# Two heads' scores per issue on the two row halves of TensorE, and norms written as two-source operations, in a vision-transformer kernel on one core

## The chip, the core and the metric

The kernel runs on one core of one Trainium2 chip. Its engines work side by side from their own queues: TensorE (PE in the profile, its weight loads PEld), VectorE (DVE), ScalarE (ACT), GpSimd (POOL) and the queue that issues transfers (SP). The metric is device time in microseconds of one execution, over several runs; lower is better.

## What is computed

64 images of 3x224x224 go through three parts. Each image gives 196 tokens of 192 numbers; attention has 12 heads of 16.

```python
# tokens: the image plus four shifted copies, 16x16 patches, norm, product with W
x_cat = x + four copies of x shifted by 8 pixels
t = patches(x_cat)                      # 196 tokens x 768
h = ((t - mean) * rsqrt(var + eps) * gamma + beta) @ W.T + b
# attention over the normed tokens
q, k, v = split(layernorm(h) @ qkv_weight.T)      # 12 heads of 16
q = layer_norm(q) * 16**-0.5;  k = layer_norm(k)  # over the 16 numbers of a head
h = h + (softmax(q @ k.T) @ v) @ proj_weight.T
# one of three experts per image, chosen by the mean token
h = h + w * (gelu(layernorm(h) @ W1[e] + b1[e]) @ W2[e] + b2[e])
```

## The kernel before

The program has two stages. The first runs over the 64 images and does tokens and attention; the second, from about 1550 us on, does the experts and is not touched. Nothing schedules the first stage but the order in which each engine's own instructions are written out: `step(im, ...)` exists once for each engine, and a step works on four images at once. In step n, TensorE does the scores and the weighted sum of image n (d = 0), the query, key and value products of image n+1 (d = 1), the patch product of image n+2 (d = 2) and the projection of image n-1; `finish` belongs to image n-2. Engines meet at semaphores only: `wait(engine, sem, count)`. Everything in on-chip memory is one tensor called `arena` in the profile, and the eight accumulation banks are all called `bank`, so rows are told apart by their lines.

The names that matter below:

- `scores(im, d, h)` (L1318) computes the scores of head h with two matmuls of 64 rows. Even heads lie on rows 0 to 63 and write bank `S[0]`, odd heads on rows 64 to 127 and `S[1]`. It waits for the exponential of head h-2 (`prob_ready`), which read the same bank. `exps` (L659, ScalarE) takes the exponential.
- `weigh` (L1340) multiplies probabilities by values, four heads a time; `turn_a` and `turn_y` (both L1266), `turn_o` (L1351), `turn_y2` (L1376) and `turn_qk` (L1305) are transposes; `split_product` (L1224) makes the patch, query and key, value and projection products. ScalarE's `high_a` (a copy, L616) needs `turn_a`; in ScalarE's order it stands ahead of the exponentials of heads 8 and 9, as the code below the diff shows.
- `norm_apply` (L867, VectorE) subtracts the mean and multiplies by the reciprocal root, two instructions for the two halves of the tokens. It is called twice a step, by `norm_tokens` (its result goes to `turn_y`) and by `norm_h1`.
- `norm_qk` starts with the Newton seed (L917), one integer instruction, then three Newton rounds (L923, L925, L929) between pieces of `low_x` (L845), then L935.
- GpSimd: `inverse_root` (L523, L525), three times a step, gives VectorE its reciprocal roots. Between them stand the image sums: `add_rows` (L495), `add_cols` (L505), `sum_squares` (L540, L542, L544) and `add_own` (L513). GpSimd's order in a step is roots of the tokens, roots of the normed tokens, L495, roots of image n-1, L505, L540, L542, L544, L513.

## Time and profile before

| | |
|---|---|
| time, median of 3 runs | 1917.71 us (1915.23 to 1919.89) |
| span of the profiled execution, first to last instruction | 1910.4 us |
| its instructions | 47365 |
| PE busy | 1693.9 us, 89% |
| PEld busy | 1329.8 us, 70% |
| DVE busy | 1613.5 us, 84% |
| ACT busy | 1087.9 us, 57% |
| POOL busy | 849.9 us, 44% |
| mean granted TensorE clock | 0.826 of 2.4 GHz |

The busy times are of the whole span, and the two stages differ. The chain that ended last is the list of instructions, followed back from the last, each of which released the next; "issue" in it is time in which an engine had begun nothing new and waited for nothing that the profile shows. An instruction's duration, on the other hand, includes whatever it waited for after it was started.

### The profile page before, as it was taken

The numbers are of one execution on the slowest core, as the hardware profiler recorded it, in microseconds if no ns is written. First come the engines' busy times: TensorE is split into PE (matmuls) and PEld (weight loads), VectorE is DVE, ScalarE is ACT, GpSimd is POOL, SyncE is SP. The second block draws the span as 40 slices with busy tenths as digits, with TensorE's granted clock in tenths as the row PEclk, the third lists the DMA queues.
The fourth block names the chain that finished last, engine by engine and source line by source line (L and its number), as shares of the span: only waits on it lengthen the run. The fifth ranks groups of instructions, "written<-read, shape, count | busy, mean of one in ns | idle before, by whom it ended". The sixth has DMA issues, their size and how long they took to land.

```text
span 1910.4 us, 47365 instructions
## 1 busy us (share of the span) xinstructions
PE 1693.9 (89%) x16416; PEld 1329.8 (70%) x16416; DVE 1613.5 (84%) x3756; ACT 1087.9 (57%) x2313; POOL 849.9 (44%) x785
## 2 busy tenths in 40 slices
PE   3699898988899889899889998889898879999999
PEld 3466666666666666666666666666666569999999
DVE  6688988888888898888988888988888557777777
ACT  1456656656655555555656665565557535555554
POOL 6755555555555555555555555555552100000000
PEclk7677888787877787877887778787779579999999
DMA  4312222222222222222222222222211123323322
GB/s 136 122 66 70 81 72 83 71 71 69 69 69 69 72 69 69 69 69 69 75 88 72 72 69 69 69 72 69 70 43 49 48 57 88 88 83 89 86 84 80
DMA packets 75713, 142.41 MB, mean 75 GB/s; under 512 B 10471, under 2 KB 58537, under 8 KB 75627
## 3 DMA queue, kind: packets, MB, share of 16 engines
q1 hardware_dynamic: 75660, 141.72, 23.3%
q8 instruction: 31, 0.51, 0.1%
q14 instruction: 22, 0.18, 0.0%
HBM read 109.57 MB, written 32.11 MB: 74 GB/s over the span
## 4 chain that ended last, share of the span: by engine, by line
PE 38%; DVE 34%; issue 18%; POOL 8%; ACT 1%; DMA 0%; DVEq 0%; POOLq 0%; SPq 0%; ACTq 0%
PE bank L1484 10%; PE bank L1224 10%; PE bank L1233 9%; POOL arena L525 5%; DVE arena L845 5%; DVE arena L867 4%; PE bank L1318 3%; DVE arena L935 3%; DVE arena L908 3%; DVE arena L854 3%; POOL arena L523 2%; DVE arena L888 2%; DVE arena L925 2%; PE bank L1351 2%; PE bank L1340 2%
## 5 line engine op out<-in xcount | busy, mean ns | idle before, releaser
L1224 PE MATMUL bank<-arena 128*98 128x193 f16 (+2 forms) x4608 | 658.4, 309 | 32.2 <-DVE arena L902 14.9
L1224 PEld LDWEIGHTS bank<-arena 96*98 96x98 f16 (+1 forms) x4608 | 526.0, 149 | 157.1 <-issue 35.6
L867 DVE TENSOR_SCALAR arena<-arena 98x192 f32<-98x192 f32 x256 | 433.5, 1733 | 65.3 <-POOL arena L525 65.3
L659 ACT ACTIVATE arena<-bank 98x392 f32<-98x392 f32 x768 | 364.2, 499 | 162.2 <-PE bank L1318 154.9
L523 POOL TENSOR_TENSOR arena<-arena 98x2 f32<-98x2 f32 x192 | 56.3, 293 | 652.5 <-DVE arena L879 344.0
L1318 PE MATMUL bank<-arena 64*98 64x196 f16 x1536 | 247.9, 301 | 1.6 <-ACT arena L659 1.4
L1484 PE MATMUL bank<-arena 128*98 128x192 f16 x2304 | 221.1, 246 | 0.0
L1484 PEld LDWEIGHTS bank<-arena 128*98 128x98 f16 x2304 | 198.8, 124 | 0.0
L1233 PE MATMUL bank<-arena 128*128 128x196 f16 (+1 forms) x1920 | 195.9, 249 | 2.8 <-DMA arena<-y_scratch 2.8
L1318 PEld LDWEIGHTS bank<-arena 64*98 64x98 f16 x1536 | 109.0, 137 | 123.1 <-issue 86.9
L495 POOL TENSOR_TENSOR arena<-arena 128x1260 f32<-128x1260 f32 x64 | 183.7, 2870 | 6.1 <-DMA arena<-in_own 6.1
L1340 PE MATMUL bank<-arena 98*32 98x196 f32 x3072 | 183.9, 361 | 0.6 <-ACT arena L659 0.6
L1266 PE MATMUL bank<-arena 98*96 98x98 f32 x512 | 83.6, 297 | 111.2 <-DVE arena L867 82.6
L513 POOL TENSOR_TENSOR arena<-arena 128x1176 f32<-128x1176 f32 x64 | 171.3, 2677 | 0.3
L1233 PEld LDWEIGHTS bank<-arena 128*128 128x128 f16 (+1 forms) x1920 | 166.6, 98 | 3.2 <-issue 3.0
L634 ACT ACTIVATE arena<-arena 98x768 f16<-98x768 f32 x128 | 101.1, 838 | 105.6 <-DVE arena L935 105.6
L786 ACT ACTIVATE arena<-arena 128x392 f16<-128x392 f32 x192 | 101.8, 530 | 103.7 <-PE bank L1484 103.7
L1266 PEld LDWEIGHTS bank<-arena 98*96 98x96 f32 x512 | 53.0, 147 | 134.7 <-DVE arena L867 91.7
L625 ACT ACTIVATE arena<-bank 98x384 f32<-98x384 f32 x128 | 62.8, 490 | 142.7 <-PE bank L1224 141.5
L1174 DVE SCALAR_TENSOR_TENSOR arena<-arena 128x392 f16<-128x392 f32 x192 | 103.0, 563 | 48.1 <-ACT arena L786 48.1
L525 POOL TENSOR_TENSOR arena<-arena 98x2 f32<-98x2 f32 x192 | 135.5, 706 | 15.0
L505 POOL TENSOR_TENSOR arena<-arena 128x1176 f32<-128x1176 f32 x64 | 137.3, 2145 | 0.3
(107 smaller groups left out, 2494.8 us busy)
## 6 DMA issues: line engine op xcount, KB each, us to landing
arena<-in_opposite SPq DMA_DIRECT2D x64, 675.0 KB, 4.0
arena<-in_own SPq DMA_DIRECT2D x64, 588.0 KB, 5.0
h_scratch<-arena SPq DMA_DIRECT2D x64, 147.0 KB
arena<-h_scratch SPq DMA_DIRECT2D x64, 147.0 KB
out<-arena SPq DMA_DIRECT2D x64, 147.0 KB
y_scratch<-arena SPq DMA_DIRECT2D x128, 49.0 KB, 1.9
y_scratch<-arena SPq DMA_DIRECT2D x64, 98.0 KB, 2.1
arena<-y_scratch SPq DMA_DIRECT2D x64, 98.0 KB, 2.4
```

The lines of the kernel that those rows point to most:

```text
L495: pool.tensor_tensor(row_sum, opp_x[s][:, :, 0:SIDE, :], opp_x[s][:, :, 1:OPP, :], ALU.add).then_inc(rows_added, 1)
L505: pool.tensor_tensor(xcat[s].rearrange("p c (r q) -> p (c r) q", q=SIDE), rows[:, :, 0:SIDE], rows[:, :, 1:OPP], ALU.add).then_inc(cols_ad ...
L513: pool.tensor_tensor(flat, flat, own_x[s], ALU.add).then_inc(xcat_ready, 1)
L525: pool.tensor_tensor(dst, shifted, minus_half, ALU.pow).then_inc(done, 1)
L659: act.activation(prob[h], S[h % 2][0:T, 0:2 * G], ACT.Exp, scale=HD ** 0.5 / (S_QK * S_QK)).then_inc(prob_ready[h], 1)
L867: last = dve.tensor_scalar(dst[:, j], src[:, j], mv[:, j, 0:1], rstd[:, j:j + 1], ALU.subtract, ALU.mult)
L1224: last = pe.matmul(dst, left(a, k), right(b, k)[:, cols], start=(n == 0), stop=(n == len(pairs) - 1))
L1233: last = pe.matmul(dst, left(x_half, w_half, chunk, slice(0, rows)), right(x_half, w_half, chunk, slice(0, rows)), start=(n == 0), stop=(n ...
L1266: last = pe.transpose(dst[0:KC, k * G + j * T:k * G + (j + 1) * T], src[:, j, k * KC:(k + 1) * KC], ident[0:T, 0:T])
L1318: last = pe.matmul(S[h % 2][0:T, k * G:(k + 1) * G], kT[s][rows, h // 2, k * T:(k + 1) * T], qT[s][rows, h // 2, :], start=True, stop=True)
L1340: last = pe.matmul(dst[HW * q:HW * (q + 1), 0:G], val[s][:, k, h], prob[h][:, k * G:(k + 1) * G], start=(k == 0), stop=(k == 1))
L1484: last = pe.matmul(bank[3 + 2 * s + j][0:T, 0:D], hidT[m][:, a, c * G + j * T:c * G + (j + 1) * T], w2_sel[s][:, b, 2 * m + c], start=(m = ...
```

## The change

TensorE now issues scores by pairs of heads: `scores(im, d, pair)` waits for both banks and alternates the heads, so two matmuls on different row halves stand side by side. Twelve calls a step become six, and their places in the step are new. On VectorE, `norm_apply` and the Newton seed no longer take the `tensor_scalar` form, with one tensor source and per-row or constant operands, but `scalar_tensor_tensor`, in which the second operand is a tensor: the reciprocal root repeated along the row, and a constant tensor `root_seed` that GpSimd sets once. ScalarE's order changes only in that the exponential of head 3 moves into the step before.

```diff
+            pool.memset(root_seed, float(0x5F3759DF))
...
-                    last = dve.tensor_scalar(dst[:, j], src[:, j], mv[:, j, 0:1], rstd[:, j:j + 1],
-                                             ALU.subtract, ALU.mult)
+                    last = dve.scalar_tensor_tensor(dst[:, j], src[:, j], mv[:, j, 0:1],
+                                                    rstd[:, j:j + 1].to_broadcast([T, D]),
+                                                    ALU.subtract, ALU.mult)
...
-                dve.tensor_scalar(qk_rs.bitcast(I32), qk_var.bitcast(I32), -0.5, float(0x5F3759DF),
-                                  ALU.mult, ALU.add).then_inc(qk_step[0], 1)
+                dve.scalar_tensor_tensor(qk_rs.bitcast(I32), qk_var.bitcast(I32), -0.5, root_seed,
+                                         ALU.mult, ALU.add).then_inc(qk_step[0], 1)
...
-                wait(pe, prob_ready[(h - 2) % HEADS], im.upto(d if h >= 2 else d - 1))
-                rows = slice(64 * (h % 2), 64 * (h % 2) + 64)
+                for h in (first, first + 1):
+                    wait(pe, prob_ready[(h - 2) % HEADS], im.upto(d if h >= 2 else d - 1))
                 for k in range(2):
-                    last = pe.matmul(S[h % 2][0:T, k * G:(k + 1) * G], kT[s][rows, h // 2, k * T:(k + 1) * T],
-                                     qT[s][rows, h // 2, :], start=True, stop=True)
-                last.then_inc(scores_ready[h], 1)
+                    for h in (first, first + 1):
+                        rows = slice(64 * (h % 2), 64 * (h % 2) + 64)
+                        last = pe.matmul(S[h % 2][0:T, k * G:(k + 1) * G], kT[s][rows, h // 2, k * T:(k + 1) * T],
+                                         qT[s][rows, h // 2, :], start=True, stop=True)
+                        if k == 1:
+                            last.then_inc(scores_ready[h], 1)
```

ScalarE's order around `high_a`, which stays as it is:

```python
                if project:
                    high_a(im)
                exps(im, 0, 8)
                exps(im, 0, 9)
```

TensorE in the middle of a step, from the first `weigh` to `turn_y` and the scores behind it, before the change (L1340 is `weigh`, L1318 scores, the first L1266 `turn_a`, L1305 `turn_qk`, L1224 98x192 the projection, the last L1266 `turn_y`; x2 is one head, x4 two):

```order
L1340 MATMUL bank<-arena 32x196 x8
L1318 MATMUL bank<-arena 98x196 x4
L1266 MATMUL bank<-arena 96x98 x4
L1340 MATMUL bank<-arena 32x196 x8
L1305 MATMUL bank<-arena 128x98 x12
L1318 MATMUL bank<-arena 98x196 x2
L1224 MATMUL bank<-arena 98x192 x12
L1318 MATMUL bank<-arena 98x196 x2
L1305 MATMUL bank<-arena 128x98 x12
L1318 MATMUL bank<-arena 98x196 x2
L1340 MATMUL bank<-arena 32x196 x8
L1318 MATMUL bank<-arena 98x196 x2
```

The same stretch of the changed kernel (L1348 is `weigh`, L1325 scores, L1269 `turn_a` and then `turn_y`, L1308 `turn_qk`, L1227 the projection):

```order
L1348 MATMUL bank<-arena 32x196 x8
L1269 MATMUL bank<-arena 96x98 x4
L1325 MATMUL bank<-arena 98x196 x4
L1348 MATMUL bank<-arena 32x196 x8
L1308 MATMUL bank<-arena 128x98 x12
L1227 MATMUL bank<-arena 98x192 x12
L1308 MATMUL bank<-arena 128x98 x12
L1325 MATMUL bank<-arena 98x196 x4
L1348 MATMUL bank<-arena 32x196 x8
L1269 MATMUL bank<-arena 96x98 x4
```

The scores of heads 10 and 11 were two single calls, behind `turn_qk` and behind the projection; now they are one pair directly behind `turn_a`, ahead of the second `weigh`. Heads 8 and 9 went ahead of this stretch, and heads 0 and 1 of the next image became one pair. Between `turn_a` and `turn_y` there are two groups of scores now where there were four.

VectorE from the copy of the queries to the Newton seed, before (L867 is `norm_h1`'s half of `norm_apply`, L917 the seed):

```order
L952 COPY arena<-bank 128x588 [waits scores_ready11,stack_T1]
L867 TENSOR_SCALAR arena<-arena 98x192 [waits ln2_stat2,y2T_ready]
L867 TENSOR_SCALAR arena<-arena 98x192
L963 RECIPROCAL arena<-bank 98x12 [waits aT_ready,o_tokens]
L963 RECIPROCAL arena<-bank 98x12
L967 TENSOR_TENSOR arena<-bank,arena 98x192 [waits den_inv]
L967 TENSOR_TENSOR arena<-bank,arena 98x192
L908 TENSOR_REDUCE arena<-arena 98x24 [waits qk_squared0]
L908 TENSOR_REDUCE arena<-arena 98x24 [waits qk_squared1]
L917 TENSOR_SCALAR arena<-arena 98x48 [waits qk_summed1,qk_summed0]
```

And in the changed kernel:

```order
L955 COPY arena<-bank 128x588 [waits scores_ready11,stack_T1]
L869 SCALAR_TENSOR_TENSOR arena<-arena 98x192 [waits ln2_stat2,y2T_ready]
L869 SCALAR_TENSOR_TENSOR arena<-arena 98x192
L966 RECIPROCAL arena<-bank 98x12 [waits aT_ready,o_tokens]
L966 RECIPROCAL arena<-bank 98x12
L970 TENSOR_TENSOR arena<-bank,arena 98x192 [waits den_inv]
L970 TENSOR_TENSOR arena<-bank,arena 98x192
L911 TENSOR_REDUCE arena<-arena 98x24 [waits qk_squared0]
L911 TENSOR_REDUCE arena<-arena 98x24 [waits qk_squared1]
L920 SCALAR_TENSOR_TENSOR arena<-arena 98x48 [waits qk_summed1,qk_summed0]
```

Nothing moved here; three instructions changed their form, and their waits are the same.

## Rows read from the trace of the kernel before

**Rows 1.** Source view of L980: one instruction an image; first and last start

```profile
L980 DVE SCALAR_TENSOR_TENSOR arena<-bank,arena x64: 541/544/558, 111.4 to 1538.2; 98x384 f32<-98x384 f32 x64
```

**Rows 2.** Three steps: length, busy PE, PEld, DVE, ACT, POOL, clock, DMA

```profile
707.80:732.10 24.30, 22.39 (x190) 16.59 (x188) 20.94 (x50) 13.56 (x31) 13.32 (x13) 0.72 0.20 68
732.10:755.00 22.90, 21.09 (x199) 15.57 (x195) 21.03 (x51) 14.00 (x31) 13.17 (x13) 0.78 0.22 72
...
1445.00:1462.30 17.30, 16.61 (x198) 12.53 (x194) 15.25 (x52) 12.68 (x30) 5.56 (x9) 1.00 0.09 23
```

**Rows 3.** Chain that ended last, 728 to 752: start, us, what

```profile
732.30 2.58 issue
...
737.97 3.33 issue
...
744.08 1.12 issue
```

**Rows 4.** Groups of VectorE by line: busy us, mean ns, idle before

```profile
L867 DVE TENSOR_SCALAR arena<-arena 98x192 f32<-98x192 f32 x256 | 433.5, 1733 | 65.3 <-POOL arena L525 65.3
L845 DVE SCALAR_TENSOR_TENSOR arena<-arena 128x196 f16<-128x196 f32 x366 | 129.8, 355 | 0.0
...
L917 DVE TENSOR_SCALAR arena<-arena 98x48 int32<-98x48 int32 x64 | 65.5, 1023 | 6.8
...
L923 DVE SCALAR_TENSOR_TENSOR arena<-arena 98x48 f32<-98x48 f32 x192 | 40.9, 213 | 0.3
```

**Rows 5.** Timeline 707 to 721, VectorE and GpSimd: start, us, what

```profile
707.68 2.86 POOL L495 TENSOR_TENSOR arena<-arena 128x1260 f32<-128x1260 f32 x1
707.83 3.13 DVE L867 TENSOR_SCALAR arena<-arena 98x192 f32<-98x192 f32 x2 [0.80 <-POOL arena L525]
...
713.44 2.15 POOL L505 TENSOR_TENSOR arena<-arena 128x1176 f32<-128x1176 f32 x1
713.59 4.18 DVE L867 TENSOR_SCALAR arena<-arena 98x192 f32<-98x192 f32 x2 [0.20 <-POOL arena L525]
...
715.55 1.42 POOL L540 TENSOR_TENSOR arena<-arena 128x588 f32<-128x588 f32 x1
...
717.05 0.60 POOL L542 TENSOR_TENSOR arena<-arena 128x196 f32<-128x196 f32 x1
...
718.28 2.67 POOL L513 TENSOR_TENSOR arena<-arena 128x1176 f32<-128x1176 f32 x1
...
719.72 1.27 DVE L917 TENSOR_SCALAR arena<-arena 98x48 int32<-98x48 int32 x1
```

**Rows 6.** Timeline of VectorE in a late step without L495, L505, L513

```profile
1444.46 0.67 DVE L867 TENSOR_SCALAR arena<-arena 98x192 f32<-98x192 f32 x2 [0.80 <-POOL arena L525]
```

**Rows 7.** Timelines of VectorE and GpSimd among the first images

```profile
51.68 1.82 DVE L944 SCALAR_TENSOR_TENSOR arena<-arena 98x384 f16<-98x384 f32 x2
...
53.04 3.16 POOL L495 TENSOR_TENSOR arena<-arena 128x1260 f32<-128x1260 f32 x1
...
74.46 2.69 DVE L923 SCALAR_TENSOR_TENSOR arena<-arena 98x48 f32<-98x48 f32 x1
...
74.31 2.77 POOL L513 TENSOR_TENSOR arena<-arena 128x1176 f32<-128x1176 f32 x1
```

**Rows 8.** Timeline 727 to 736 at full clock, TensorE and ScalarE

```profile
727.44 0.37 PE L1318 MATMUL bank<-arena 64*98 64x196 f16 x4
...
728.22 0.88 PE L1340 MATMUL bank<-arena 98*32 98x196 f32 x16
...
729.65 0.37 PE L1318 MATMUL bank<-arena 64*98 64x196 f16 x2
...
733.49 0.37 PE L1318 MATMUL bank<-arena 64*98 64x196 f16 x2
735.30 0.89 PE L1266 MATMUL bank<-arena 98*96 98x98 f32 x4 [1.44 <-DVE arena L867]
...
728.72 0.87 ACT L659 ACTIVATE arena<-bank 98x392 f32<-98x392 f32 x2
```

More of the change, by code:

```diff
@@ L146, in build_vit @@
         qk_t = take(T, 4 * HEADS)
+        root_seed = take(T, 4 * HEADS)
         h0 = [take(T, 2, D) for _ in range(4)]
@@ L1307, in turn_qk, with scores @@
                 last.then_inc(stack_T[r], 1)
-            def scores(im, d, h):
+            def scores(im, d, pair):
                 s = im.slot(d)
-                if h % 6 == 0:
-                    wait(pe, q_ready[h // 6], im.upto(d))
-                    wait(pe, k_ready[h // 6], im.upto(d))
-                wait(pe, prob_ready[(h - 2) % HEADS], im.upto(d if h >= 2 else d - 1))
-                rows = slice(64 * (h % 2), 64 * (h % 2) + 64)
-                for k in range(2):
-                    last = pe.matmul(S[h % 2][0:T, k * G:(k + 1) * G], kT[s][rows, h // 2, k * T:(k + 1) * T],
-                                     qT[s][rows, h // 2, :], start=True, stop=True)
-                last.then_inc(scores_ready[h], 1)
+                first = 2 * pair
+                if first % 6 == 0:
+                    wait(pe, q_ready[first // 6], im.upto(d))
+                    wait(pe, k_ready[first // 6], im.upto(d))
+                for h in (first, first + 1):
+                    wait(pe, prob_ready[(h - 2) % HEADS], im.upto(d if h >= 2 else d - 1))
+                for k in range(2):
+                    for h in (first, first + 1):
[4 more added lines that the diff above has]
+                            last.then_inc(scores_ready[h], 1)
             def weigh(im, d, g):
@@ L1393, in _ @@
             scores(zero, 0, 0)
+            turn_y(zero, 1)
             scores(zero, 0, 1)
-            turn_y(zero, 1)
-            scores(zero, 0, 2)
             def step(im, patches, prepare, project, finish):
-                scores(im, 0, 3)
-                scores(im, 0, 4)
+                scores(im, 0, 2)
                 if prepare:
@@ L1406, in step @@
                     turn_y2(im, -2)
-                scores(im, 0, 5)
+                scores(im, 0, 3)
                 if patches:
                     patches_mm(im, 2, 0)
-                scores(im, 0, 6)
-                scores(im, 0, 7)
+                scores(im, 0, 4)
                 if patches:
@@ L1414, in step @@
                 weigh(im, 0, 0)
-                scores(im, 0, 8)
-                scores(im, 0, 9)
                 if project:
                     turn_a(im)
+                scores(im, 0, 5)
                 weigh(im, 0, 1)
@@ L1421, in step @@
                     turn_qk(im, 1, 0)
-                scores(im, 0, 10)
                 if project:
                     project_mm(im)
-                scores(im, 0, 11)
                 if prepare:
@@ L1429, in step @@
                 weigh(im, 0, 2)
-                if prepare:
-                    scores(im, 1, 1)
                 if patches:
@@ L1434, in step @@
                 if prepare:
-                    scores(im, 1, 2)
+                    scores(im, 1, 1)
                 turn_o(im, 0)
```

12 lines of the change are left out of this document (6 added, 6 removed).

## The prediction

> **What bounds the kernel now.** The first stage is 64 nearly equal steps, and I read one step before the whole. The residual of an image (L980) starts first at 111.4 us and last at 1538.2 us [rows 1]; in the first 57 of the 63 distances between its starts, the mean is 23.04 us. Most are 22.9 us and six of them 24.3 or 24.4 us; rows 2 has one of each kind, side by side. The clock says nothing against this: it is 0.78 in a short step and 0.72 in a long one, so TensorE runs at 1.2 GHz for some 40 to 55% of a step and the step is still 22.9 us. TensorE is called busy for 21.1 of 22.9 us, but it is not the bound: in the late steps, in which GpSimd has no L495, L505 and L513 left to do, the same TensorE work fits in 17.3 us, at clock 1.00, with 16.6 us busy [rows 2].
>
> The chain of waits through a short step has three pieces of "issue", 2.58, 3.33 and 1.12 us, together 7.0 us [rows 3]. The timeline shows what they are [rows 5]. GpSimd starts L495 at 707.68 and ends at 710.54; VectorE starts its two L867 at 707.83 and needs 3.13 us for them, until 710.96. GpSimd does L505 and L540 from 713.44 to 716.97 and L542 from 717.05; VectorE's next two L867 take 4.18 us, until 717.77. GpSimd's L513 ends at 720.95, VectorE's L917 at 720.99. Where no such sum runs, two L867 take 0.67 us [rows 6]. So L867, with its mean of 1733 ns, and L917, with 1023 ns [rows 4], mostly wait inside the instruction for GpSimd's instruction to end. The step is one serial chain of VectorE and GpSimd, and these waits are part of it.
>
> **The two-source forms.** If the new forms did not wait, four L867 and one L917 would fall from 7.96 us a step (4 x 1.733 + 1.023) to about 1.6 us (4 x 0.355 + 0.213, from L845 and L923 [rows 4]). Everything hangs on whether they wait. Steady steps hardly answer that, since the present two-source instructions L845, L923 and L944 stand where GpSimd is idle or has just been waited for. The first images do [rows 7]. L923 has both sources in the arena and a mean of 0.213 us, but at 74.46 it took 2.69 us, until 77.15, beside an L513 that ended at 77.08. Two L944, 0.56 us each elsewhere, took 1.82 us from 51.68. And L495, 2.86 us in rows 5, took 3.16 us at 53.04 behind the second of them. Both engines held each other up, as with L867. In the new L867 source and repeated reciprocal root are both in the arena, and so are both sources of the seed. I therefore take it that they wait as before.
>
> The Trainium skill says the same in "SBUF — State Buffer", section "Who interferes with whom": a VectorE instruction with two SBUF inputs contends with a GpSimd instruction that reads SBUF. By this rule the trace agrees, with three meetings and none against. A second rule speaks against the change, in "VectorE: DVE Perf Modes", section "Why `tensor_tensor` can't do 2×_2P or 4×": a two-source instruction cannot use both read ports for one tensor, so fp32 goes at one element a cycle where `tensor_scalar` takes two. By that page and its clock of 0.96 GHz each of the 256 norms would be 0.1 us longer, 26 us of VectorE in all, an estimate beside which the sum below stands by rows.
>
> What the form costs, from rows: the old seed ended 0.04 us behind GpSimd (720.99 against 720.95) and the two-source L923, of the same 48 elements, 0.07 us (77.15 against 77.08). That is 0.03 us more for 48 elements and by the same slope 0.12 us for 192. On the chain of a step lie: `norm_tokens`, one instruction that is released by GpSimd (+0.12 us) and one free (0.355 against 0.335, +0.02); the seed (+0.03); and GpSimd itself, if a half of `norm_h1` now gets in between L505 and L540, as L944 got in ahead of L495: that cost L495 0.30 us for 384 elements, so I take 0.10 us for 192. Together 0.27 us a step. `norm_h1`'s own gain or loss is covered, because VectorE waits for L513 at the seed anyway. In 58 steps that have GpSimd's sums: **+15.7 us**. Bounds: nothing, if the slopes are noise, and 0.5 us a step, 29 us, if all four norms lie on the chain.
>
> **The pairs.** Two heads back to back already ran side by side: four matmuls take 0.37 us (727.44), as much as the two of a single head (729.65) [rows 8]. So the pair form by itself gains nothing for the three pairs that were there; what falls away is three of nine groups, 0.3 us each at full clock (from 727.44 to the next group at 727.75), 0.9 us of TensorE a step. The Trainium skill gives up to 2x for contractions of 64 rows or fewer ("TensorEngine Tiling (Array Packing)", section "Theoretical Speedup"); by that, half of the scores' time would go. By these rows it is a third.
>
> The moved pair costs more. Scores of heads 10 and 11 stand directly behind `turn_a`, and need the exponentials of heads 8 and 9, which ScalarE does behind the copy that waits for `turn_a`. In rows 8 TensorE is through with `turn_a` at 728.22 and these exponentials end at 729.59: 1.37 us in which TensorE now stands still, with the second `weigh`, `turn_qk`, the projection and `turn_y` queued behind. Before, `weigh` and `turn_qk` filled this time. Does it reach the chain? From the second `weigh` (728.22) to the last scores' end (733.86) are 5.64 us, and `turn_y` follows only at 735.30, because it waits for L867. With three groups fewer this stretch is 4.7 us; begun at 729.6 or 729.9, behind the pair, it ends at about 734.6. At full clock it is hidden by VectorE's wait, with 0.7 us to spare. At half clock it is up to twice as long and ends at 737 to 739, 2 to 4 us late; the wait for L513 at the seed (1.27 us, rows 5) swallows a part. Then TensorE sets the end of the step, as it does now in the six long ones, at 24.3 instead of 22.9 us. A pause of 1.4 us more in the middle of the step, in front of small matmuls, lets the clock fall there more often; before the one fall of rows 8's step TensorE had stood still for 1.44 us. I take 14 long steps instead of 6: 8 x 1.4 = **+11.2 us**. Bounds: six fewer (-8 us) and all of the others (51 x 1.4, +71 us).
>
> In the three late steps without GpSimd's sums nothing covers TensorE: 17.3 - 0.9 + 1.4 + about 0.5 for a wait of each following pair on two exponentials, 18.3 us, **+3 us**. The one `memset` more is at the start, 0.1 us; the second stage is the same.
>
> **Sum.** 15.7 + 11.2 + 3 = 29.9 us on a span of 1910.4 us gives 1940.3; the median of the runs is 7.3 us above the span, so 1917.7 + 29.9 = **1947.6 us**. Differences under 0.2% (3.8 us) are about what a measurement of this kernel cannot tell from none.
>
> **Rivals.** (A) As forecast, both waits stay, 1922 to 1985 us: 0.60. (B) The forms cost nothing that can be seen and the long steps stay as many or get fewer: 1912 to 1921 us, 0.17. Nearly all of it is "same". The even 22.9 us at very different clocks speak for it, since the chain hardly feels TensorE. (C) The new forms do not wait for GpSimd: faster. Then 6.3 us of a step's chain go, TensorE and ScalarE become the bound, and the step is 18.3 us at full clock: 4.7 x 58 = 275 us less. With the stand-still the clock would not stay full; TensorE's 16.6 - 0.9 = 15.7 us at the mean of 0.78 are 20.1, with 1.9 us of standing 22.0 us a step: 1.0 x 58, **1858 us**. It decides from the point that a norm beside L495 takes under 1 us. For it speaks that a repeated operand may need no second read, which no row shows; against it rows 7. 0.13. (D) The clock falls in nearly every step behind the new stand-still, and TensorE sets the pace: 51 x 1.4 + 3 = 74 us and part of the forms, about **1995 us**: 0.10. For it speaks that TensorE's slack at half clock is gone in my working.
>
> Slower holds A but for a little, and D: 0.68; same 0.16; faster 0.16 (C and the low end of B). The range that leaves C and the far side of D out is 1910 to 1985 us.
>
> **What would show it.** In the changed kernel the norm (L869) should keep a mean near 1.75 us and the seed near 1.0 us; most steps should be 23.1 to 23.3 us; scores at L1325 should be 0.37 us for four and a wait of TensorE of about 1.4 us for ScalarE's exponential should stand behind the first L1269 of a step; `turn_y` should still wait for VectorE in most steps. I am wrong if L869 has a mean near 0.4 us (C), or if the chain of a usual step runs through TensorE and the mean clock of the stage falls below 0.7 (D).

## The result and the profile after the change

The changed kernel takes 1975.76 us (median of 4 runs, 1974.22 to 1978.2) against 1917.14 us for the kernel before beside it (4 runs, 1915.23 to 1919.89): ratio 1.0305, 95% interval 1.029 to 1.0319, 58.6 us slower. The forecast was 1947.6 us, 29.9 us slower. A second measurement of the same kernel in another group of runs gave 1972.71 us and 1.0302 [1.0274, 1.0329].

First the page: span, busy times, and the chain that ended last by engine.

```profile
span 1976.4 us, 47749 instructions
...
PE 1657.5 (84%) x16416; PEld 1325.6 (67%) x16416; DVE 1573.6 (80%) x3756; ACT 1089.0 (55%) x2313; POOL 855.9 (43%) x786
...
PE 57%; DVE 18%; issue 16%; ACT 4%; POOL 3%; DMA 0%; DVEq 0%; ACTq 0%; SPq 0%; POOLq 0%
```

TensorE and VectorE are both busy for less time than before (1657.5 against 1693.9 us, 1573.6 against 1613.5 us), in a span that is 66 us longer. What grew is waiting. TensorE's part of the last chain went from 38 to 57%; before, that line was

```profile
PE 38%; DVE 34%; issue 18%; POOL 8%; ACT 1%; DMA 0%; DVEq 0%; POOLq 0%; SPq 0%; ACTq 0%
```

The residual's starts (now L983) and two steps between them answer to [rows 1] and [rows 2]; the columns are those of [rows 2].

```profile
L983 DVE SCALAR_TENSOR_TENSOR arena<-bank,arena x64: 543/545/558, 115.6 to 1602.7; 98x384 f32<-98x384 f32 x64
```

```profile
736.63:759.77 23.14, 18.42 (x172) 14.26 (x174) 20.44 (x52) 12.16 (x27) 13.13 (x12) 0.81 0.22 71
759.77:784.40 24.63, 21.83 (x210) 15.63 (x210) 18.89 (x52) 15.45 (x34) 13.33 (x12) 0.77 0.21 67
```

More than half of the steps are long now, mostly every second one. The distances between the residual's starts, read this way in every kernel, give the table on which the rest of this document leans. "Long" is a step over 23.7 us, "short" is the median of the steps up to 23.7 us, and the last column has the six distances in which the pipeline runs out (among them those without GpSimd's sums).

| kernel | first 57 steps, us | long | short, us | last six, us |
|---|---|---|---|---|
| before | 1313.3 | 6 | 22.87 | 113.6 |
| after | 1361.8 | 33 | 23.04 | 125.4 |
| forms only | 1328.4 | 8 | 23.06 | 117.0 |
| pairs only | 1353.2 | 37 | 22.87 | 125.2 |
| sixth pair later | 1318.6 | 3 | 23.04 | 113.7 |
| single heads moved | 1363.2 | 57 | none | 118.7 |
| fifth pair back | 1359.3 | 52 | 23.04 | 122.9 |
| both pauses filled | 1349.2 | 22 | 23.04 | 126.2 |
| pair later, old forms | 1312.2 | 2 | 22.89 | 113.3 |
| norm_h1's form only | 1316.3 | 7 | 22.89 | 114.2 |
| norms on ScalarE | 1232.4 | 0 | 22.24 | 122.3 |

The long steps are of two kinds. Of the changed kernel's 33, 24 take some 24.6 us at a clock of 0.77, and nine take 24.1 us at 0.86. "Pairs only" has 11 of the first kind (24.6 to 26.1 us) and 26 of the second (23.9 to 24.0 us); "single heads moved" has one and 56, "fifth pair back" one and 51. The six of the kernel before take 24.3 to 24.4 us, at 0.71.

After against before that is 48.5 us in the 57 steps, 11.8 us in the last six, 4.2 us ahead of the first residual (which the second profile of the same kernel does not repeat: there it starts at 111.1 us), and 1.5 us in the second stage.

The costliest VectorE group answers to the first of [rows 4]:

```profile
L869 DVE SCALAR_TENSOR_TENSOR arena<-arena 98x192 f32<-98x192 f32 x256 | 404.8, 1620 | 29.5 <-POOL arena L527 29.5
```

A mean of 1620 ns beside some 370 ns where nothing is in its way (two take 0.74 us, below): the norm waits inside the instruction for GpSimd as it did before. The seed has a mean of 754 ns. The timelines of VectorE and GpSimd, as [rows 5] for before (start, length):

```profile
733.44 3.27 DVE L869 SCALAR_TENSOR_TENSOR arena<-arena 98x192 f32<-98x192 f32 x2 [0.39 <-POOL arena L527]
...
739.35 4.27 DVE L869 SCALAR_TENSOR_TENSOR arena<-arena 98x192 f32<-98x192 f32 x2 [0.35 <-POOL arena L527]
...
745.58 1.20 DVE L920 SCALAR_TENSOR_TENSOR arena<-arena 98x48 int32<-98x48 int32 x1
```

```profile
733.29 2.87 POOL L497 TENSOR_TENSOR arena<-arena 128x1260 f32<-128x1260 f32 x1
...
739.20 2.15 POOL L507 TENSOR_TENSOR arena<-arena 128x1176 f32<-128x1176 f32 x1
...
742.80 0.60 POOL L544 TENSOR_TENSOR arena<-arena 128x196 f32<-128x196 f32 x1
...
744.04 2.68 POOL L515 TENSOR_TENSOR arena<-arena 128x1176 f32<-128x1176 f32 x1
```

The pair of norms beside L497 ends 0.55 us behind it (736.71 against 736.16; before, 710.96 against 710.54, 0.42 us), the pair beside L507 to L544 ends 0.22 us behind L544 (743.62 against 743.40; before, 0.12 us), and the seed 0.06 us behind L515 (746.78 against 746.72; before, 0.04 us). These are the forecast's small terms. Where no sum runs, as in [rows 6], two norms take 0.74 us now, 0.07 us more than the 0.67 us there:

```profile
1497.89 0.74 DVE L869 SCALAR_TENSOR_TENSOR arena<-arena 98x192 f32<-98x192 f32 x2
```

GpSimd itself is not held up here: from the start of L507 to that of L544 are 3.60 us, and the same stretch of [rows 5] has 3.61 us.

Now TensorE in the middle of a step, answering to [rows 8]. L1348 is `weigh`, L1269 `turn_a`, L1325 the sixth pair; the last row is the query, key and value product (L1227) of the step that follows:

```profile
749.25 0.88 PE L1348 MATMUL bank<-arena 98*32 98x196 f32 x16
751.64 0.52 PE L1269 MATMUL bank<-arena 98*96 98x98 f32 x4 [1.51 <-DVE arena L998]
753.92 0.37 PE L1325 MATMUL bank<-arena 64*98 64x196 f16 x4 [1.76 <-ACT arena L661]
754.22 1.54 PE L1348 MATMUL bank<-arena 98*32 98x196 f32 x16
...
765.08 6.00 PE L1227 MATMUL bank<-arena 96*98 96x384 f16 x24
```

TensorE stands still twice within 3.8 us, 1.51 us ahead of `turn_a` (waiting for VectorE) and 1.76 us ahead of the sixth pair (waiting for ScalarE's exponentials). Before, it did not stand still at all in front of the next scores behind `turn_a` in any of the 57 steps; now it does in all 57. In 24 of them both pauses stand, as here, and the clock is at 1.2 GHz behind the second: the granted clock is 1.00 from 740.7 to 754.1 us and 0.50 from 754.3 to 771.2 us, and the same sixteen `weigh` matmuls take 1.54 us at 754.22 and 0.88 us at 749.25. In the other 33 only the second pause stands (1.45 us in the median), and `weigh` behind it takes 0.87 or 0.88 us. VectorE's waits grew (engine, line waited for: us in total, times, longest us):

```profile
DVE arena L905 <- ACT arena L618: 56.9, 32, 2.6
DVE arena L955 <- PE bank L1308: 55.2, 64, 3.4
DVE arena L911 <- ACT arena L627: 50.7, 53, 2.8
...
DVE arena L878 <- PE bank L1261: 25.3, 36, 3.5
```

In the kernel before, the same four waits (its L902, L952, L908, L875) are

```profile
DVE arena L902 <- ACT arena L616: 28.9, 24, 3.7
DVE arena L908 <- ACT arena L625: 19.7, 20, 2.8
...
DVE arena L875 <- PE bank L1258: 10.5, 7, 3.5
...
DVE arena L952 <- PE bank L1305: 2.2, 2, 1.4
```

L955 copies the turned queries, and the norms of `norm_tokens` are queued behind it. `turn_qk` (L1308), which it waits for, is queued on TensorE behind the sixth pair and the second `weigh`. L905 needs `turn_y`, L911 the query, key and value product, and L878 the sums of the patches (L1261, which TensorE does behind the patch product). Behind the pauses of 750 to 754 us these waits are:

```profile
756.89 0.47 DVE L955 COPY arena<-bank 128x588 f16<-128x588 f16 x1 [1.45 <-PE bank L1308]
...
763.09 0.56 DVE L905 SCALAR_TENSOR_TENSOR arena<-bank,arena 96x392 f16<-96x392 f32 x1 [1.78 <-ACT arena L618]
...
769.71 0.58 DVE L911 TENSOR_REDUCE arena<-arena 98x24 f32<-98x408 f32 x1 [1.34 <-ACT arena L627]
...
775.82 0.16 DVE L878 TENSOR_SCALAR arena<-bank 98x2 f32<-98x2 f32 x1 [0.60 <-PE bank L1261]
```

Not every wait makes the step longer. The first two do not. The queries' wait is 1.4 to 1.6 us in the 24 short steps and some 0.3 us in the 33 long ones: the norm behind the copy waits for GpSimd's L497 in any case and ends 0.54 us behind it in this step, as the pair at 733.44 did with 0.55 us. The wait for `turn_y` is swallowed in the same way: the norms behind it end at 766.75 us, 0.22 us behind L544, as in the step before. The last two do count. L911 puts the seed's end 0.7 us further behind the residual than in the step before, and the late patch sums and the root that follows them add 0.8 us; together they are the 1.5 us by which this step, from 759.77 to 784.40 us, is longer. Both wait for work that TensorE did at half clock: L1227 takes 6.00 us here and 3.14 us at full clock. All 24 steps of 24.6 us are of this kind, one behind each image with two pauses.

The nine steps of 24.1 us come otherwise. There the query, key and value product ran at full clock, TensorE then stood still for 2.45 us ahead of `turn_y2`, waiting for VectorE's L970, and the patch products behind that pause ran partly at half clock, 5.5 us for the two of a step instead of 3.5 us. So L878 waits 0.8 us in these nine, and L905 and L911 do not wait. A kernel below has this in nearly every step, with its rows.

The chain (start, length, what, as in [rows 3]) runs through TensorE's queue here, at half clock, and in this stretch holds none of the "issue" pieces that [rows 3] has for the waits for GpSimd:

```profile
753.92 0.37 PE bank L1325 x4
754.29 1.47 PE bank L1348 x16
755.75 1.09 PE bank L1308 x12
756.85 1.92 PE bank L1227 x12
```

### The profile page after: what moved, and what is told of

Read it like the earlier page. It is cut to its first block, busy times and chain, and to the rows that moved or that the text cites. A ratio compares the mean times of both kernels' runs of the same rounds, so it can differ in the third digit from the quotient of the medians.

```text
span 1976.4 us, 47749 instructions
## 1 busy us (share of the span) xinstructions
PE 1657.5 (84%) x16416; PEld 1325.6 (67%) x16416; DVE 1573.6 (80%) x3756; ACT 1089.0 (55%) x2313; POOL 855.9 (43%) x786
## 4 chain that ended last, share of the span: by engine, by line
PE 57%; DVE 18%; issue 16%; ACT 4%; POOL 3%; DMA 0%; DVEq 0%; ACTq 0%; SPq 0%; POOLq 0%
PE bank L1227 19%; PE bank L1484 10%; PE bank L1236 8%; PE bank L1348 6%; PE bank L1325 4%; PE bank L1308 4%; DVE arena L869 3%; POOL arena L527 3%; DVE arena L847 2%; ACT arena L661 2%; PE bank L1359 2%; PE bank L1269 2%; DVE arena L856 2%; DVE arena L911 1%; DVE arena L938 1%
## 5 line engine op out<-in xcount | busy, mean ns | idle before, releaser
L1227 PE MATMUL bank<-arena 128*98 128x193 f16 (+2 forms) x4608 | 641.4, 305 | 16.7 <-DVE arena L847 13.1
L1227 PEld LDWEIGHTS bank<-arena 96*98 96x98 f16 (+1 forms) x4608 | 525.3, 149 | 113.2 <-issue 31.9
L869 DVE SCALAR_TENSOR_TENSOR arena<-arena 98x192 f32<-98x192 f32 x256 | 404.8, 1620 | 29.5 <-POOL arena L527 29.5
L661 ACT ACTIVATE arena<-bank 98x392 f32<-98x392 f32 x768 | 346.6, 498 | 65.4 <-PE bank L1325 64.4
L525 POOL TENSOR_TENSOR arena<-arena 98x2 f32<-98x2 f32 x192 | 54.3, 283 | 708.8 <-DVE arena L882 386.2
L1325 PE MATMUL bank<-arena 64*98 64x196 f16 x1536 | 173.8, 311 | 119.9 <-ACT arena L661 113.5
L1325 PEld LDWEIGHTS bank<-arena 64*98 64x98 f16 x1536 | 79.9, 142 | 195.8 <-ACT arena L661 125.6
L1348 PE MATMUL bank<-arena 98*32 98x196 f32 x3072 | 207.4, 397 | 0.0
L497 POOL TENSOR_TENSOR arena<-arena 128x1260 f32<-128x1260 f32 x64 | 183.5, 2867 | 7.4 <-DMA arena<-in_own 7.4
L515 POOL TENSOR_TENSOR arena<-arena 128x1176 f32<-128x1176 f32 x64 | 171.2, 2674 | 0.3
L1269 PE MATMUL bank<-arena 98*96 98x98 f32 x512 | 83.0, 295 | 82.4 <-DVE arena L998 42.9
L527 POOL TENSOR_TENSOR arena<-arena 98x2 f32<-98x2 f32 x192 | 142.8, 744 | 15.0
L1269 PEld LDWEIGHTS bank<-arena 98*96 98x96 f32 x512 | 51.7, 144 | 134.4 <-issue 80.8
L507 POOL TENSOR_TENSOR arena<-arena 128x1176 f32<-128x1176 f32 x64 | 137.3, 2145 | 0.3
L1308 PEld LDWEIGHTS bank<-arena 98*128 98x128 f16 x1536 | 97.9, 117 | 57.1 <-issue 52.1
```

The lines of the kernel that those rows point to most:

```text
L497: pool.tensor_tensor(row_sum, opp_x[s][:, :, 0:SIDE, :], opp_x[s][:, :, 1:OPP, :], ALU.add).then_inc(rows_added, 1)
L515: pool.tensor_tensor(flat, flat, own_x[s], ALU.add).then_inc(xcat_ready, 1)
L527: pool.tensor_tensor(dst, shifted, minus_half, ALU.pow).then_inc(done, 1)
L661: act.activation(prob[h], S[h % 2][0:T, 0:2 * G], ACT.Exp, scale=HD ** 0.5 / (S_QK * S_QK)).then_inc(prob_ready[h], 1)
L869: last = dve.scalar_tensor_tensor(dst[:, j], src[:, j], mv[:, j, 0:1], rstd[:, j:j + 1].to_broadcast([T, D]), ALU.subtract, ALU.mult)
L1227: last = pe.matmul(dst, left(a, k), right(b, k)[:, cols], start=(n == 0), stop=(n == len(pairs) - 1))
```

## The experiments

Each ratio compares a kernel with the kernel before on the same chip, in one of three groups of runs; before had medians of 1915.6, 1921.56 and 1917.39 us in them, so kernels of different groups are compared by ratio.

**The forms alone.** The kernel before with the two-source norms and seed, and `root_seed`.

```diff
+            pool.memset(root_seed, float(0x5F3759DF))
...
-                    last = dve.tensor_scalar(dst[:, j], src[:, j], mv[:, j, 0:1], rstd[:, j:j + 1],
-                                             ALU.subtract, ALU.mult)
+                    last = dve.scalar_tensor_tensor(dst[:, j], src[:, j], mv[:, j, 0:1],
+                                                    rstd[:, j:j + 1].to_broadcast([T, D]),
+                                                    ALU.subtract, ALU.mult)
...
-                dve.tensor_scalar(qk_rs.bitcast(I32), qk_var.bitcast(I32), -0.5, float(0x5F3759DF),
...
+                dve.scalar_tensor_tensor(qk_rs.bitcast(I32), qk_var.bitcast(I32), -0.5, root_seed,
```

> The kernel before with the two-source norms and seed alone; scores one head at a time, as before. Theory A (the new forms wait for GpSimd like the old ones and stream their 192 elements at half the pace): short steps 22.9 + 0.15 to 0.27 us, time +9 to +16 us over before, L867 still near 1.7 us. Theory B (the forms are the larger part of the 58.6 us): +30 us or more. Theory C (a wait is saved that the pairs then lose): faster than before.

Measured 1933.56 us, ratio 1.0094 [1.0079, 1.011], 18.0 us more: 2 us above the band of theory A, and far from B and C. Short steps are 23.06 us, 0.19 us longer, eight steps are long instead of six, and the last six take 3.4 us more. Its norms, like those of the changed kernel, wait for GpSimd:

```profile
L869 DVE SCALAR_TENSOR_TENSOR arena<-arena 98x192 f32<-98x192 f32 x256 | 453.9, 1812 | 65.3 <-POOL arena L527 65.3
```

**The pairs alone.** The changed kernel with `tensor_scalar` back in the norms, as shown, and in the seed.

```diff
-                    last = dve.scalar_tensor_tensor(dst[:, j], src[:, j], mv[:, j, 0:1],
-                                                    rstd[:, j:j + 1].to_broadcast([T, D]),
-                                                    ALU.subtract, ALU.mult)
+                    last = dve.tensor_scalar(dst[:, j], src[:, j], mv[:, j, 0:1], rstd[:, j:j + 1],
+                                             ALU.subtract, ALU.mult)
...
```

> The changed kernel with norms and seed back in the one-source form: pairs alone. Theory A (the stand-still of TensorE behind the turn of the attention output makes more than half of the steps long ones): +40 to +50 us over before, some 30 of 57 steps at 24.3 us and the rest at 22.9. Theory B (the forms were the larger part): +10 to +20 us.

Measured 1963.01 us, 1.0244 [1.023, 1.0258], 47.4 us more. Short steps are back at 22.87 us, and 37 are long, but only 11 of them by the way that theory A had in mind: 26 are 23.9 to 24.0 us long at a clock of 0.86. The scores and their places carry most of the loss.

**The sixth pair later.** The changed kernel, with heads 10 and 11 behind the second `weigh` and the first `turn_qk`.

```diff
                 if project:
                     turn_a(im)
-                scores(im, 0, 5)
                 weigh(im, 0, 1)
                 if prepare:
                     turn_qk(im, 1, 0)
+                scores(im, 0, 5)
                 if project:
                     project_mm(im)
```

> The changed kernel with the pair of heads 10 and 11 behind the second weighing and the first turn of queries and keys, where head 10 alone stood before. If the stand-still of 1.4 us in front of this pair is what makes the long steps, most of the loss goes: +10 to +25 us over before. If it is waiting for two banks at once (the form of the pair), the time stays near +58 us.

Measured 1926.14 us, 1.0059 [1.0043, 1.0074], 10.5 us more: one line of the order gives back 48 of the 58.6 us. Three steps are long. The pair now waits for nothing, although a pause ahead of `turn_a` is still there:

```profile
753.75 0.51 PE L1269 MATMUL bank<-arena 98*96 98x98 f32 x4 [0.85 <-DVE arena L998]
754.20 0.87 PE L1348 MATMUL bank<-arena 98*32 98x196 f32 x16
...
756.09 0.37 PE L1325 MATMUL bank<-arena 64*98 64x196 f16 x4
```

and of VectorE's late waits there is little left, the one for `turn_qk` not among them:

```profile
DVE arena L911 <- ACT arena L627: 11.1, 6, 2.8
DVE arena L905 <- ACT arena L618: 10.5, 7, 2.6
```

**Single heads at the new place.** The kernel before with heads 10 and 11 moved directly behind `turn_a`, still one by one, with nothing else changed.

```diff
                 if project:
                     turn_a(im)
+                scores(im, 0, 10)
+                scores(im, 0, 11)
                 weigh(im, 0, 1)
                 if prepare:
                     turn_qk(im, 1, 0)
-                scores(im, 0, 10)
                 if project:
                     project_mm(im)
-                scores(im, 0, 11)
```

> The kernel before with the single scores of heads 10 and 11 moved to directly behind the turn of the attention output, where the pair stands in the changed kernel; no pairs, old norms. If the place is the cause and not the pairing: +30 to +50 us. If the pairing is the cause: within 10 us of before.

Measured 1969.43 us, 1.0284 [1.0268, 1.03], 53.8 us more. The place costs this much without pairs and without the new forms. That is 4 us above the band that was expected. The steps are of the second kind: all but the first are 23.9 us, at a mean clock of 0.86, higher than the 0.80 of the same 57 steps before.

```profile
710.28:734.18 23.90, 19.38 (x193) 14.68 (x191) 20.95 (x51) 13.91 (x30) 13.33 (x12) 0.86 0.20 69
```

```profile
741.55 0.91 PE L1376 MATMUL bank<-arena 98*128 98x98 f32 x4 [2.63 <-DVE arena L967]
...
742.88 3.15 PE L1224 MATMUL bank<-arena 128*98 128x193 f16 x18
...
746.46 2.39 PE L1224 MATMUL bank<-arena 128*98 128x193 f16 x18
...
751.66 0.75 PE L1318 MATMUL bank<-arena 64*98 64x196 f16 x4 [0.97 <-ACT arena L659]
752.34 0.87 PE L1340 MATMUL bank<-arena 98*32 98x196 f32 x16
```

```profile
749.15 0.16 DVE L875 TENSOR_SCALAR arena<-bank 98x2 f32<-98x2 f32 x1 [0.61 <-PE bank L1258]
...
753.88 0.47 DVE L952 COPY arena<-bank 128x588 f16<-128x588 f16 x1 [0.50 <-PE bank L1305]
```

Behind the new pause the clock is full (0.87 us for `weigh`). L952 waits 0.50 us, but that costs nothing: the norm behind it starts 0.11 us behind GpSimd's root, as in the kernel before. What is late is the patch sums. TensorE stands still for 2.63 us ahead of `turn_y2`, the granted clock from 741.1 to 747.8 us is 0.50, the two patch products take 5.5 us instead of 3.5 us, and L875 waits for them: 43.7 us in 59 images, where it was 10.5 us in seven before.

```profile
DVE arena L875 <- PE bank L1258: 43.7, 59, 2.5
```

So here too the loss comes by the clock, at another pause than the one that the move made, and although TensorE's mean clock is higher than before. Before, in 42 of the 57 steps, the two patch products ran at full clock, and the half clock fell on the query, key and value product or on less.

**The sixth pair later, with the old forms.** The order of "the sixth pair later" and the one-source forms, of the seed too.

```diff
-                scores(im, 0, 5)
                 weigh(im, 0, 1)
                 if prepare:
                     turn_qk(im, 1, 0)
+                scores(im, 0, 5)
...
-                    last = dve.scalar_tensor_tensor(dst[:, j], src[:, j], mv[:, j, 0:1],
-                                                    rstd[:, j:j + 1].to_broadcast([T, D]),
-                                                    ALU.subtract, ALU.mult)
+                    last = dve.tensor_scalar(dst[:, j], src[:, j], mv[:, j, 0:1], rstd[:, j:j + 1],
+                                             ALU.subtract, ALU.mult)
...
```

> The pairs with the sixth pair behind the second weigh and turn_qk, and the norms and the seed in their old one-source forms. Theory (the forms cost 18 us, the place of heads 10 and 11 the rest, and the pairing alone gains about 7.5 us, the distance from the forms alone at 1933.6 to the pair placed later at 1926.1): 1915.6 - 7.5 = 1908 us, between 1904 and 1912, with nearly all steps at 22.9 us. Rival (the six long steps are all that pairing can save, or the forms and the place hide each other): 1913 to 1919 us.

Measured 1916.3 us against 1921.56 us, ratio 0.9968 [0.9952, 0.9985], 12 runs. The absolute time misses the expected band and lies in the rival's, but this chip's runs of before are some 6 us longer; the ratio has the expected 0.4% within its interval, and the rival's best case (1913 of 1915.6 us) just outside it. Pairing by itself, with the other places that the pairs have, is a small gain, and the two parts of the change that cost are the other two.

**Only norm_h1 in the new form.**

`two=True` picks the two-source form inside `norm_apply`.

```diff
-                norm_apply(h1[im.slot(-1)], y2, mv2, rstd2, ln2_stat, y2_ready, im, -1)
+                norm_apply(h1[im.slot(-1)], y2, mv2, rstd2, ln2_stat, y2_ready, im, -1, two=True)
```

> The kernel before with only the two norms of norm_h1 in the two-source form; norm_tokens and the seed keep theirs. My working had them off the chain but for 0.10 us by which a norm can hold GpSimd up: 0.1 x 58 = 6 us, 1919 to 1924 us. Rival 1 (the 18 us of the forms come from norm_tokens and the seed alone): 1913 to 1918 us. Rival 2 (they come from norm_h1 through GpSimd): 1928 to 1934 us.

Measured 1920.2 us against 1921.56 us (12 runs), ratio 1.0001 [0.9983, 1.0019]: nothing that can be seen, as rival 1 had it. Short steps are 22.89 us. My 0.10 us by which a norm would hold GpSimd up, 6 us in all, is outside the interval; the 18 us come from `norm_tokens` and the seed.

**The second pause filled.** The changed kernel with the second `weigh` issued twice, once ahead of the sixth pair. The extra one's result is overwritten, and `again` leaves out its `o_ready`.

```diff
+                if not again:
+                    last.then_inc(o_ready[g], 1)
...
                 if project:
                     turn_a(im)
+                weigh(im, 0, 1, again=True)
                 scores(im, 0, 5)
                 weigh(im, 0, 1)
```

> The changed kernel with the second weigh issued once more ahead of the sixth pair (its result is written again by the real one, nothing waits for it), so that TensorE has 16 matmuls to do, 0.8 us at full clock, in the pause behind turn_a. Theory 1 (the pause costs through the clock that falls behind it): some of the long steps become short, 1935 to 1965 us. Theory 2 (the pause costs by delaying what is queued behind the pair, at either clock): the filler neither helps nor costs much, 1970 to 1985 us.

Measured 1965.03 us (1957.97 to 1976.68), ratio 1.0216 [1.0183, 1.0249]: at the edge of theory 1's band, and as a ratio inside it. The profile does not explain a gain: its execution was the longest of the four, and has 33 long steps, as many as the changed kernel, and `weigh` behind the pair still takes 1.5 us in 24 of the 57 steps.

**Both pauses filled.** In addition the first `weigh` twice, ahead of `turn_a`.

```diff
+                weigh(im, 0, 0, again=True)
                 weigh(im, 0, 0)
                 if project:
                     turn_a(im)
+                weigh(im, 0, 1, again=True)
                 scores(im, 0, 5)
```

> The changed kernel with a weigh issued once more in each of the two pauses, ahead of turn_a and ahead of the sixth pair, 16 matmuls or 0.8 us at full clock each; their results are written again by the real ones. Theory 1 (the fall of the clock behind the pauses makes the long steps): fewer long steps, 0.5 to 1.5 per cent faster than the changed kernel on this chip. Theory 2 (the order alone delays what is queued behind): within 0.5 per cent of the changed kernel or slower, since 0.3 to 0.8 us of work is added where the pause is shorter than the filler.

Measured 1956.25 us, ratio 1.0208 [1.0183, 1.0232], against 1.0302 for the changed kernel in the same group: 0.8% faster although TensorE does 32 matmuls more an image. 22 steps are long instead of 30 or 33, 17 of them above 24.2 us instead of 23 or 24, and the clock of the 57 steps is 0.86 instead of 0.78 or 0.79. The pauses are shorter but not gone:

```profile
287.88 0.51 PE L1269 MATMUL bank<-arena 98*96 98x98 f32 x4 [0.68 <-DVE arena L998]
...
290.17 0.37 PE L1325 MATMUL bank<-arena 64*98 64x196 f16 x4 [0.97 <-ACT arena L661]
290.46 0.87 PE L1348 MATMUL bank<-arena 98*32 98x196 f32 x16
```

Here `weigh` behind the pair takes 0.87 us, as in 42 of the 57 steps; in 15 it takes 1.5 us, against 24 and 26 in the two profiles of the changed kernel. The filler can only delay the queue (the queries' waits are 69.4 us in all, against 55.2 and 59.6 us), so I put these 16 us down to the clock. The pauses are not gone, so its share of the loss may well be larger.

**The fifth pair back.** The changed kernel with heads 8 and 9 between the first `weigh` and `turn_a`, as before.

```diff
-                scores(im, 0, 4)
                 if patches:
                     patches_mm(im, 2, 1)
                 weigh(im, 0, 0)
+                scores(im, 0, 4)
```

> The changed kernel with the fifth pair (heads 8, 9) back between the first weigh and turn_a, where the two heads stood before; the sixth pair stays behind turn_a. Theory 1 (the stand-still in front of the sixth pair is enough by itself, as the single heads moved there showed with +54 us, whatever stands ahead of turn_a): 1955 to 1976 us. Theory 2 (it takes the wait of turn_a with nothing ahead of it as well): 1925 to 1945 us.

Measured 1972.47 us, 1.0302 [1.0277, 1.0328], against 1972.71 us for the changed kernel in the same group. Where heads 8 and 9 stand changes the pattern (52 steps over 23.7 us, nearly all 23.9, instead of 23.0 and 24.6 by turns) and not the time, as theory 1 had it.

**The changed kernel again**, the measure for that group.

> The changed kernel once more, as the measure for the other runs of this chip: 1.029 to 1.032 times the kernel before. If the kernel with one filled pause was really faster than it, this stands again above the 1.0216 measured there; if that was the scatter of its chip, this comes out at 1.02 to 1.03 too.

Measured 1972.71 us, 1.0302 [1.0274, 1.0329], as expected, so the kernels with filled pauses are really faster than it: their intervals end at 1.0249 and 1.0232.

**The norms on ScalarE.** The order of "the sixth pair later", the old seed, and the four norms of a step taken off VectorE: ScalarE applies them, with the reciprocal root as scale and minus mean times root as bias. Both heads of a pair share a semaphore here, so that ScalarE waits once for them.

```diff
+            def norm_apply(src, dst, nb, rstd, stat, dst_ready, im, d):
+                wait(act, stat, im.upto(d))
+                for j in range(2):
+                    last = act.activation(dst[:, j], src[:, j], ACT.Identity, bias=nb[:, j:j + 1],
+                                          scale=rstd[:, j:j + 1])
+                last.then_inc(dst_ready, 1)
...
+                dve.tensor_reduce(nmean, mv[:, :, 0:1], AX_X, ALU.add, negate=True).then_inc(neg, 1)
...
+                pool.tensor_tensor(nb, nmean, rstd, ALU.mult).then_inc(done, 1)
```

> The same, and the four norms of a step moved from VectorE to ScalarE (Identity with the reciprocal root as scale and minus mean times root as bias, which GpSimd multiplies; one small reduce more on VectorE, one small multiply more on GpSimd; ScalarE waits once for both heads of a pair). VectorE then has no norm that can wait inside the instruction for a GpSimd sum, nor for its port. Theory (these waits are the step's chain): of 7.3 us for the four norms of a step some 3 to 5 us leave the chain, 0.9 us (two norms on ScalarE) and some 0.5 us (two small instructions with their semaphores) come back: step 19.5 to 21.5 us, 1720 to 1850 us. Rival (the waits only shift to other VectorE instructions, to ScalarE's queue or to TensorE at half clock): 1890 to 1960 us.

Measured 1844.01 us (1841.18 to 1848.42), ratio 0.9605 [0.9575, 0.9634]: 4% faster than before and 6.8% faster than the changed kernel. On ScalarE a norm takes 541 ns in the mean, where it took 1.6 to 1.8 us on VectorE. Two of them take 0.98 us beside a running sum of GpSimd, and also where nothing runs on GpSimd:

```profile
L614 ACT ACTIVATE arena<-arena 98x192 f32<-98x192 f32 x256 | 126.1, 541 | 43.8 <-POOL arena L537 40.2
```

```profile
715.80 0.98 ACT L614 ACTIVATE arena<-arena 98x192 f32<-98x192 f32 x2 [0.30 <-POOL arena L537]
```

```profile
715.66 2.86 POOL L499 TENSOR_TENSOR arena<-arena 128x1260 f32<-128x1260 f32 x1
```

Its steps vary between 19.7 and 23.4 us with TensorE's clock at 0.65 to 0.92; what sets the pace now was not worked out:

```profile
693.99:716.28 22.29, 17.68 (x197) 13.87 (x198) 16.37 (x49) 15.90 (x38) 14.84 (x17) 0.91 0.23 74
```

VectorE is busy for 16 us of this step instead of 21. Of the 72 us between this kernel and the one with the pair later and the old forms the 57 steps give 80 back (1232.4 against 1312.2 us), while the last six are 9 us longer.

**The same with the fifth pair back.** The edit of "the fifth pair back", on this kernel.

> The kernel with the norms on ScalarE and the fifth pair back between the first weigh and turn_a, where TensorE otherwise stands still for 2.8 us in some steps, waiting for VectorE's low_y2. Theory (part of that pause is filled by 0.3 us of scores and their exponentials start later, the sixth pair has weigh ahead of it): between 1835 and 1850 us, little change. Rival (the exponentials of heads 8 and 9 come too late for ScalarE's queue, which now carries the norms): 1855 to 1880 us.

Measured 1857.39 us, 0.9693 [0.967, 0.9716]: 0.9% slower than the last, as the rival had it. With ScalarE carrying the norms, the place of these exponentials counts.

## Why the prediction was right in direction and short in size

The forecast, 1947.6 us, was on the right side, and 1975.76 us is within its range. The mechanisms named, norms that wait as before and a stand-still in front of the sixth pair that makes long steps at half clock, are found, the second with a part missing. The measured loss is nearly twice the forecast one, and that it lies within the range owes something to luck: 14 long steps was taken and not worked out, and the range was as wide as it was because its upper bound had nearly all steps long. Step by step:

1. **What bounds the kernel: right.** The norms' waits for GpSimd were called part of the step's chain. With the norms off VectorE the first stage lost 80 us.
2. **The two-source forms wait: right.** 1620 ns a norm in the changed kernel and 1812 ns in the forms alone, where a norm that did not wait would take some 370. Rival C falls. The Trainium skill's rule on contention ("SBUF — State Buffer", section "Who interferes with whom") held for the new form. The same section has `tensor_scalar` contend too when it reads one tensor through both ports, and by these rows the old form meets the same wait (1733 ns).
3. **The forms' price, 15.7 us: right in sum, one part wrong.** Measured 18.0 us [1.0079, 1.011]. The norm beside L497 gives 0.13 us for my 0.14 (my 0.02 for the free norm was 0.035: 0.74 against 0.67 us for two), the seed 0.02 for 0.03. The 0.10 us through GpSimd (0.15 us by its own row, 0.30 us for 384 elements) are not there (`norm_h1` alone: 1.0001, and 3.60 for 3.61 us in GpSimd's row). Short steps grew by 0.17 us in the changed kernel and 0.19 us with the forms alone, not 0.27. The 26 us that the page on VectorE's performance modes in the Trainium skill ("VectorE: DVE Perf Modes", section "Why `tensor_tensor` can't do 2×_2P or 4×") would add, 0.1 us a norm, are not seen: 256 x 0.035 is 9 us of VectorE, and most of that in instructions that wait anyway. That the sum still came out near is luck: what made up for the 0.10 us I had not counted, a few long steps more and 3.4 us in the last six.
4. **Pairing by itself: right.** Four matmuls take 0.37 us, as in [rows 8]. The saving of three groups is real and small: 0.9968 of before.
5. **The stand-still, 1.37 us: right in place and size** (1.45 us at full clock, 1.76 us in the step shown).
6. **The long steps, "14 instead of 6: 8 x 1.4 = +11.2 us": the term that was mis-sized.** They are 33, and 57 steps took 48.5 us more. Less the forms' 9.7 us (57 x 0.17) that leaves 38.8 us, or 27 x 1.44 us: the price of one was right, and their number more than three times too low. Two things are behind that. The clock is half behind the pair in 24 steps and each is followed by a long one; in all 24 a pause ahead of `turn_a` (1.3 to 1.5 us) stands together with the new one, which the forecast had not looked at. And nine steps, or nearly all with single heads moved, are long by a path that the forecast does not have: full clock behind the pair, a pause ahead of `turn_y2`, and the patch products at half clock. What the forecast did follow, `turn_y` with "0.7 us to spare" at full clock, came out: it waits some 0.73 us for VectorE in the 33 steps with the clock full.
7. **The late steps, +3 us: too small.** The last six distances took 11.8 us more, and 9.8 us of that fall in the first three, those I had costed: 22.2, 23.0 and 23.5 us instead of 20.4, 17.2 and 21.2. I had taken full clock for them; in the second the clock went from 1.00 to 0.73.
8. **Rival D** (the clock falls in nearly every step, 1995 us) was nearer in size than the forecast, but not in kind: the clock is half behind the pair in 24 of 57 steps, and the mean clock of these steps is 0.79 against 0.80 before, not below 0.7. With single heads moved it is 0.86, while every step grew by 1.0 us.

Of the signs that were named, the scores (0.37 us for four), TensorE's wait of 1.45 us and `turn_y`'s wait for VectorE in most steps (33 of 57) came; the norm's mean is 1620 instead of 1750 ns, since it starts later into GpSimd's sum behind a late L955 or L905, the seed's 754 instead of 1000 ns, and fewer than half of the steps are short.

By these traces the whole of the place's loss in the 57 steps comes by way of TensorE at half clock, in one of the two stretches that VectorE's chain waits for; only a part of it was tested by a run, the 16 us that filling the pauses gave back. Why the clock fell ahead of the patch products with single heads moved, and why one filled pause was faster in the runs and not in its profile, is open.

## What to carry to other kernels

A wait that is new in the list of waits need not be the loss: the copy of the queries waits 1.5 us in steps no longer than others, because the norm behind it ends with GpSimd's sum in any case. Put the same landmarks of a short and a long step side by side and see from which on they differ. A pause in TensorE's queue can cost more by the clock behind it, or behind the next pause, than by its length; and the mean clock does not tell that, since it matters which work runs at half clock. And when one engine's instructions last several times their free length beside another engine's, moving them to an engine that does not share the obstacle can be worth more than another form of the same instruction: 4% here, against 0.9% lost by the form.

## What the runs showed of the hardware

- A norm with one tensor source and per-row operands, and one with two sources, both wait inside the instruction on VectorE while GpSimd's sum runs (1776 and 1835 ns in the two kernels with the sixth pair later). The second ends 0.10 to 0.13 us further behind GpSimd's end.
- The wait does not end between two GpSimd instructions that follow each other closely: the pair of norms at 739.35 takes 4.27 us, through L507, which ends at 741.35, and on to 0.22 us behind the end of L544. And GpSimd loses nothing by it (L507 takes 2.15 us with either form). In the first images GpSimd did lose 0.30 us [rows 7], where VectorE had started first; whether that order decides who is held up was not tried.
- ScalarE is untouched by the same sum: 0.98 us for two norms inside GpSimd's 2.86 us, and 0.98 us for two with GpSimd idle.
- At a granted clock of 0.50 sixteen `weigh` matmuls take 1.54 us instead of 0.88 us. A kernel can be slower with a higher mean clock: single heads moved, 0.86 and 2.8% longer, since the half clock fell on the patch products.
- Added work on TensorE can shorten the time: 32 matmuls more an image, put where it stood still, and 0.8% less.
